# Choosing experts after the down-projection instead of before it, in a small vision layer with a dense mixture of experts

## The chip, the cores and the metric

One core of a Trainium2 chip runs the whole layer in one launch. The metric is the device time in microseconds of one execution; before is the median of three runs. Engines are named as in the profile: PE is TensorE (with PEld for its weight loads), DVE is VectorE, ACT is ScalarE, POOL is GpSimd, SP is SyncE.

## The reference, cut to what matters

Patches of 32 images become 16 tokens of width 64 each. A layer norm, a landmark attention with an iterated pseudo-inverse and a residual follow, and then a second layer norm and the mixture of experts with 8 experts, 64 to 128 to 64, of which two are chosen per token. Both chosen experts count with weight one.

```python
gate_scores = x @ Wg + bg
_, idx = jax.lax.top_k(gate_scores, 2)
mask = jax.nn.one_hot(idx, 8, dtype=x.dtype).sum(axis=-2)          # 0 or 1 per token and expert
h = jax.nn.gelu(jnp.einsum('td,edh->teh', x, W1) + b1[None], approximate=False)
y = jnp.einsum('teh,ehd->ted', h, W2) + b2[None]
out = jnp.einsum('ted,te->td', y, mask)
```

The mask is linear in the sum, so it can be applied to `h`, ahead of the down-projection, or to `y`, behind it.

## The kernel before

Each image is 17 rows: one row stands for the padding of the attention, 16 are tokens. Seven images make a tile of 119 rows, and there are five tiles, the last with four images (68 rows). All engines run their own instruction streams, written out by hand, and meet through semaphores; each engine works strictly in its written order.

The kernel has three parts. First a pipeline over the tiles embeds, normalises, projects, scores and builds the attention matrices (to about 50 us). DVE does some constants in it: `other_constants`, between its step 0 and 1, copies a one-hot table `onehot` and three scaled identities. Then six iterations of the pseudo-inverse run over all tiles (to about 125 us), small fp16 matmuls on TensorE. Last comes the tail, a software pipeline over steps `s` from 1 to 6, in which step `s` works on the attention of tile `s-1` and on the experts of tile `s-2`.

TensorE's order in step `s` of the tail is: `gates(s-2)`, `attention(s-1)`, the first half of the up-projection `up(s-2, 0)` (four experts), `turn_picks(s-2)` (transposes the 0/1 picks), `up(s-2, 1)`, `picks(s-2)`, in step 3 the last `mix_of`, `turn_z(s-1)` (transposes the normalised rows of the next tile), and `down(s-2)`. `picks` broadcasts the transposed picks over the 128 hidden rows with eight one-hot matmuls, into PSUM banks 6 and 7. `down` starts with the bias product (`pickT` by `b2`) and adds eight experts onto it in one PSUM group of 64 columns.

DVE's order in step `s` is: `choose(s-2)` (reads the gates, ranks the experts, writes `pick`), `attention_out(s-1)` and `normalise_h2(s-1)` (with a power on POOL between them), `pick_hidden(s-2, half)` for both halves (the GELU's result times the broadcast picks), `mix_out` and `spread_mix` in early steps, and `result(s-2)` (one add, PSUM to SBUF), whose output SP then stores. ACT does `gelu(s-2, 0)`, `pick_out(s-2)` (copies the turned picks to SBUF twice, as bf16 and as fp32), `gelu(s-2, 1)`, `spread_mix`, and `z_out(s-1)`.

Turned z, the gates, the turned picks share PSUM bank 3 (`B_MISC`), one after the other.

Of the kernel before, what the change touches and what calls it, by code (L numbers as in the profile page):

```python
# [28 lines left out]
BF16 = mybir.dt.bfloat16  # L29
F16 = mybir.dt.float16  # L30
ALU = mybir.AluOpType
# [9 lines left out]
D = 64  # L41
# [3 lines left out]
EXPERTS = 8  # L45
# [29 lines left out]
def vit_layer(nc, x_in, p128_in, p65_in, p119_in, b2_in, cst_in, out):  # L75
    with ExitStack() as ctx:
# [94 lines left out]
        pickT = sb("pickT", [128, 2, RMAX])  # L171
        pickTb = sb("pickTb", [128, 2, RMAX], BF16)
        onehot = sb("onehot", [128, EXPERTS, HIDDEN], BF16)
        hid = sb("hid", [HIDDEN, 2, EXPERTS, RMAX])
        hidm = sb("hidm", [HIDDEN, 2, EXPERTS, RMAX])

# [14 lines left out]
        def B_MIX(t): return t % 2  # L191
        def B_FFN(t): return t % 2
        B_ATT, B_MISC, B_UP, B_PICK = 2, 3, 4, 6

# [13 lines left out]
        mix_done, att_done, zt_done, gate_done = (sem(n) for n in ("mix_done", "att_done", "zt_done", "gate_done"))  # L208
        up_done, pickT_done, pickb_done, ffn_done = (sem(n) for n in (
            "up_done", "pickT_done", "pickb_done", "ffn_done"))  # L210

# [15 lines left out]
        h2_read, arg2_ready, zn_ready = sem("h2_read"), sem("arg2_ready"), sem("zn_ready")  # L227
        gate_read, pick_ready, pickT_ready, hidm_ready, res_ready = (sem(n) for n in (
            "gate_read", "pick_ready", "pickT_ready", "hidm_ready", "res_ready"))

# [30 lines left out]
        def by_image(ap):  # L261
# [10 lines left out]
                 ("bd", bd[:, 0:TILES - 1, :, :, RMAX:], 0.0), ("bd", bd[:, TILES - 1, :, :, R[-1]:], 0.0),  # L272
                 ("b2", b2[:], 0.0), ("pickT", pickT[:], 0.0), ("pickTb", pickTb[:], 0.0),
                 ("zT", zT[D:, :, :], 0.0), ("zT", zT[D:D + 1, :, :], 1.0),
# [26 lines left out]
        def _(pool):  # L301
# [11 lines left out]

            group_ends = [filled("pickTb"), filled("zT"), len(fills)]
            for n in range(group_ends[0]):
# [34 lines left out]
        def _(act):  # L350
# [158 lines left out]
            def gelu(t, half):  # L509
                act.wait_ge(up_done, 2 * t + half + 1)  # L510
                if t >= 2 and half == 0:
                    act.wait_ge(hidm_ready, 2 * (t - 1))
                nc.scalar.activation(hid[:, t % 2, 4 * half:4 * half + 4, 0:R[t]],  # L513
                                     bank(B_UP + half, HIDDEN, 4 * R[t]).rearrange("p (e n) -> p e n", e=4),
                                     ACT.Gelu).then_inc(hid_ready, 1)

            def pick_out(t):
                p = t % 2
                act.wait_ge(pickT_done, t + 1)
                if t >= 2:  # L520
                    act.wait_ge(ffn_done, t - 1)
                src = bank(B_MISC, EXPERTS, R[t])
                nc.scalar.copy(pickTb[0:EXPERTS, p, 0:R[t]], src).then_inc(pickT_ready, 1)
                nc.scalar.copy(pickT[0:EXPERTS, p, 0:R[t]], src).then_inc(pickT_ready, 1)

# [19 lines left out]
        def _(dve):  # L545
# [22 lines left out]
            def other_constants():  # L568
                nc.vector.tensor_copy(onehot[:, :, :],
                                      ident[:, 0:EXPERTS][:, :, None].broadcast_to([128, EXPERTS, HIDDEN])).then_inc(setup_done, 1)  # L570
                for n, factor in enumerate((-3.5 * S, 2.75 * S, -3.375 * S)):
                    ts(times[:, n, :], ident, factor, None, ALU.mult).then_inc(setup_done, 1)
# [212 lines left out]

            def pick_hidden(t, half):
                p = t % 2
                dve.wait_ge(pickb_done, 2 * t + half + 1)
                dve.wait_ge(hid_ready, 2 * t + half + 1)
                if t >= 2:  # L790
                    dve.wait_ge(ffn_done, t - 1)
                tt(hidm[:, p, 4 * half:4 * half + 4, 0:R[t]], hid[:, p, 4 * half:4 * half + 4, 0:R[t]],  # L792
                   bank(B_PICK + half, HIDDEN, 4 * R[t]).rearrange("p (e n) -> p e n", e=4), ALU.mult
                   ).then_inc(hidm_ready, 1)

            def result(t):
                r = slice(0, R[t])
                dve.wait_ge(ffn_done, t + 1)
                tt(res[r, t, :], h2[r, t, :], bank(B_FFN(t), R[t], D), ALU.add).then_inc(res_ready, 1)

# [5 lines left out]
            for s in range(1, TILES + 2):  # L806
                if s >= 2:
                    choose(s - 2)
                if s <= TILES:
                    attention_out(s - 1)  # L810
                    normalise_h2(s - 1)
                if s >= 2:
                    pick_hidden(s - 2, 0)
                    pick_hidden(s - 2, 1)
                if s + 1 < TILES:
                    mix_out(s + 1)
                    spread_mix(s + 1)
                if s >= 2:
                    result(s - 2)

        @block.tensor
        def _(pe):
# [146 lines left out]

            pe.wait_ge(setup_done, 8)  # L970

# [32 lines left out]
            def mix_of(t):  # L1004
# [3 lines left out]
                if t >= 2:  # L1008
                    pe.wait_ge(mix_ready, t - 1)
                if t >= 4:  # L1010
                    pe.wait_ge(res_ready, t - 3)
                for k in range(HEADS):
# [15 lines left out]
            def turn_z(t):  # L1028
                pe.wait_ge(zn_ready, t + 1)
                if t >= 1:  # L1030
                    pe.wait_ge(pickT_ready, 2 * t)
                nc.tensor.transpose(bank(B_MISC, D, R[t]), zn[0:R[t], t, :], ident[0:R[t], 0:R[t]]
                                    ).then_inc(zt_done, 1)
# [22 lines left out]

            def picks(t):
                pe.wait_ge(pickT_ready, 2 * t + 1)
                for half in range(2):
                    if t >= 1:  # L1060
                        pe.wait_ge(hidm_ready, 2 * (t - 1) + half + 1)
                    for k in range(4):
                        last = mm(ps[:, B_PICK + half, k * R[t]:(k + 1) * R[t]], onehot[:, 4 * half + k, :],  # L1063
                                  pickTb[:, t % 2, 0:R[t]], start=True, stop=True)
                    last.then_inc(pickb_done, 1)

            def down(t):

                out = bank(B_FFN(t), R[t], D)
                pe.wait_ge(mix_ready, min(t + 3, TILES))  # L1070
                pe.wait_ge(pickT_ready, 2 * t + 2)
                mm(out, pickT[:, t % 2, 0:R[t]], b2[:, :], start=True, stop=False)
                for k in range(EXPERTS):
                    if k % 4 == 0:
                        pe.wait_ge(hidm_ready, 2 * t + k // 4 + 1)
                    last = mm(out, hidm[:, t % 2, k, 0:R[t]], w2[:, k, :], start=False, stop=(k == EXPERTS - 1))  # L1076
                last.then_inc(ffn_done, 1)
# [7 lines left out]
            for s in range(1, TILES + 2):  # L1085
# [6 lines left out]
                if s >= 2:  # L1092
                    up(s - 2, 0)
                    turn_picks(s - 2)
                    up(s - 2, 1)
                    picks(s - 2)
                for t in range(2, TILES):
# [91 lines left out]
```

## Time and profile before

| | |
|---|---|
| median of three runs | 175.07 us (174.85 to 175.11) |
| the profiled execution | 174.01 us |
| its span, first to last instruction | 172.2 us |
| busy: PE, PEld | 154.9 us (90%), 137.8 us (80%) |
| busy: DVE, ACT, POOL | 124.6 us (72%), 103.6 us (60%), 19.9 us (12%) |
| mean granted TensorE clock | 0.711 of full speed |

The busy times are shares of the span, averages over parts that have different limits. Matmuls are pipelined and their ends are modelled, so the time from one start to the next says more than a busy share. In a row of the timeline, merged instructions have their first start, their common length, and in brackets the idle time of the engine ahead of them and what ended it.

### The profile page before, as it was taken

The page shows a single profiled execution, that of the slowest core. Times are in us where ns is not written, and L with a number is a line of the kernel's source. Part 1 is how long each engine was busy: PE and PEld are TensorE (multiplying, and loading weights), DVE is VectorE, ACT ScalarE, POOL GpSimd, SP SyncE. Part 2 cuts the span into 40 slices and gives each one's busy share as a digit, 9 for nine tenths or more (in the row PEclk, how much of TensorE's full clock was granted, in tenths as well). Part 3 has the DMA queues.
Part 4 walks back from the last instruction along what each step waited for, and adds up shares of the span by engine and source line. Part 5 has one row for each costly group of instructions (what it writes and reads, how often), then busy time and mean ns, then how long its engine had stood idle before and what let it go on. Part 6 is the DMA issues. An engine that isn't in the chain of part 4 may idle for free.

```text
span 172.2 us, 7034 instructions
## 1 busy us (share of the span) xinstructions
PE 154.9 (90%) x2980; PEld 137.8 (80%) x2980; DVE 124.6 (72%) x332; ACT 103.6 (60%) x289; POOL 19.9 (12%) x41
## 2 busy tenths in 40 slices
PE   6869798989458999999999999999969699999984
PEld 2457566645246999999999999999959699999984
DVE  0327999978859998979889799789782525665642
ACT  3026449458339998889889789789783213313310
POOL 8846230500000000000000000000001010101100
PEclk9999999999755555555555555555555557999999
DMA  5991000000000000000000000000000000000000
GB/s 140 340 255 30 0 6 0 4 0 2 4 0 4 4 4 0 0 0 0 0 0 0 0 0 0 0 0 0 0 0 6 0 0 4 7 11 0 7 7 8
DMA packets 2315, 3.62 MB, mean 21 GB/s; under 512 B 902, under 2 KB 1277, under 8 KB 2302
## 3 DMA queue, kind: packets, MB, share of 16 engines
q1 hardware_dynamic: 1808, 2.63, 5.8%
q10 hardware_dynamic: 494, 0.80, 1.5%
q8 instruction: 10, 0.16, 0.4%
q14 instruction: 3, 0.02, 0.0%
HBM read 3.30 MB, written 0.14 MB: 20 GB/s over the span
## 4 chain that ended last, share of the span: by engine, by line
PE 69%; DVE 16%; DMA 4%; ACT 4%; issue 3%; ACTq 1%; POOL 1%; DVEq 0%; POOLq 0%
PE ps L985 29%; PE ps L976 12%; PE ps L1024 7%; PE ps L1048 6%; PE ps L1076 5%; DMA p<-p_dram 4%; DVE score L604 2%; DVE bd L256 2%; PE ps L898 2%; PE ps L830 2%; ACT mixbd L505 1%; PE ps L850 1%; PE ps L1063 1%; DVE hidm L792 1%; ACT kT L384 1%
## 5 line engine op out<-in xcount | busy, mean ns | idle before, releaser
L985 PEld LDWEIGHTS ps<-x,bd 119*128 119x128 f16 (+1 forms) x960 | 31.3, 106 | 1.7 <-DVE bd L256 1.5
L985 PE MATMUL ps<-x,bd 119*128 119x17 f16 (+1 forms) x960 | 31.4, 177 | 0.8 <-DVE bd L256 0.7
L985 PEld LDWEIGHTS ps<-q,qbd 119*128 119x128 f16 (+1 forms) x960 | 31.9, 107 | 0.0
L985 PE MATMUL ps<-q,qbd 119*128 119x17 f16 (+1 forms) x960 | 31.6, 177 | 0.0
L405 ACT ACTIVATE bd<-x,cst 119x272 f16<-119x272 f16 (+1 forms) x63 | 30.5, 529 | 0.2 <-DVE x L684 0.2
L256 DVE TENSOR_TENSOR bd<-x,blocks 119x1360 f16<-119x1360 f16 (+1 forms) x35 | 29.3, 840 | 0.0
L405 ACT ACTIVATE qbd<-q,cst 119x272 f16<-119x272 f16 (+1 forms) x54 | 26.2, 531 | 0.0
L256 DVE TENSOR_TENSOR qbd<-q,blocks 119x1360 f16<-119x1360 f16 (+1 forms) x30 | 25.2, 840 | 0.0
L976 PE MATMUL ps<-x,times 119*128 119x136 f16 (+1 forms) x120 | 23.3, 298 | 1.4 <-DVE x L684 1.4
L513 ACT ACTIVATE hid<-ps 128x476 f32<-128x476 f32 (+1 forms) x10 | 5.3, 534 | 22.2 <-PE ps L1048 22.2
L346 POOL TENSOR_TENSOR rstd<-powarg,exponent 119x1 f32<-119x1 f32 (+1 forms) x5 | 2.8, 551 | 126.3 <-DVE powarg L760 126.3
L690 DVE SCALAR_TENSOR_TENSOR x<-ps,x 119x136 f16<-119x136 f32 (+1 forms) x30 | 8.9, 297 | 6.6 <-ACT x L460 6.6
L1024 PE MATMUL ps<-v,mixbd 119*119 119x64 f32 (+1 forms) x80 | 11.8, 317 | 1.7 <-ACT mixbd L505 1.7
L976 PE MATMUL ps<-q,times 119*128 119x136 f16 (+1 forms) x60 | 13.0, 321 | 0.0
L1024 PEld LDWEIGHTS ps<-v,mixbd 119*119 119x119 f32 (+1 forms) x80 | 11.2, 230 | 1.7 <-issue 1.7
L460 ACT ACTIVATE x<-ps 119x136 f16<-119x136 f32 (+1 forms) x30 | 8.4, 282 | 6.8 <-PE ps L985 6.7
L1048 PE MATMUL ps<-zT,p 128*128 128x119 f32 (+1 forms) x80 | 12.4, 307 | 0.0
L1048 PEld LDWEIGHTS ps<-zT,p 128*128 128x128 f32 x80 | 11.4, 220 | 0.1
L700 DVE SCALAR_TENSOR_TENSOR q<-ps,q 119x136 f16<-119x136 f32 (+1 forms) x30 | 8.9, 296 | 1.4 <-ACT q L470 1.3
L1076 PE MATMUL ps<-p,hidm 128*119 128x64 f32 (+1 forms) x80 | 8.9, 265 | 0.8 <-DVE hidm L792 0.8
L470 ACT ACTIVATE q<-ps 119x136 f16<-119x136 f32 (+1 forms) x30 | 8.4, 279 | 2.0 <-PE ps L985 2.0
L1076 PEld LDWEIGHTS ps<-p,hidm 128*119 128x119 f32 (+1 forms) x80 | 8.2, 179 | 1.2 <-DVE hidm L792 1.2
(129 smaller groups left out, 238.8 us busy)
## 6 DMA issues: line engine op xcount, KB each, us to landing
x_sb<-x_l_dram SPq DMA_DIRECT2D x4, 357.0 KB, 6.9
p<-p_dram SPq DMA_DIRECT2D x2, 256.0 KB, 9.1
p<-p_dram ACTq DMA_DIRECT2D x1, 320.0 KB, 7.6
cst<-cst_dram ACTq DMA_DIRECT2D x1, 303.5 KB, 4.5
x_sb<-x_l_dram SPq DMA_DIRECT2D x1, 204.0 KB, 8.8
p<-p_dram SPq DMA_DIRECT2D x1, 192.0 KB, 2.6
p<-p_dram ACTq DMA_DIRECT2D x1, 130.5 KB, 6.5
out_dram<-res SPq DMA_DIRECT2D x4, 29.8 KB
```

The source lines that it names most:

```text
L256: return engine_tt(dst[r, t, :, :, 0:n * ROWS].rearrange("p s h (g c) -> p (s h) g c", c=ROWS), src[r, t].rearrange("p s h c -> p (s h) c" ...
L405: last = nc.scalar.activation(dst[r, t, :, :, ROWS * g:ROWS * g + ROWS].rearrange("p s h c -> p (s h) c"), src[r, t].rearrange("p s h c -> ...
L460: nc.scalar.activation(x16[r, t, 0], ps[r, B_ITER(t), C:2 * C].rearrange("p (h c) -> p h c", c=ROWS), ACT.Copy, scale=-0.25 / S).then_inc( ...
L470: nc.scalar.activation(q16[r, t, 0], ps[r, B_ITER(t), 0:C].rearrange("p (h c) -> p h c", c=ROWS), ACT.Copy, scale=1.0 / S).then_inc(qh_rea ...
L513: nc.scalar.activation(hid[:, t % 2, 4 * half:4 * half + 4, 0:R[t]], bank(B_UP + half, HIDDEN, 4 * R[t]).rearrange("p (e n) -> p e n", e=4 ...
L690: stt(x16[r, t, 1], ps[r, B_ITER(t), C:2 * C].rearrange("p (h c) -> p h c", c=ROWS), -0.25 / S, x16[r, t, 0], ALU.mult, ALU.subtract).then ...
L700: stt(q16[r, t, 1], ps[r, B_ITER(t), 0:C].rearrange("p (h c) -> p h c", c=ROWS), 1.0 / S, q16[r, t, 0], ALU.mult, ALU.subtract).then_inc(q ...
L976: mm(ps[:, B_ITER(t), at:at + C], times[r, n, :], parts[r, t, i].rearrange("p h c -> p (h c)"), start=(start and i == 0), stop=False)
L985: last = mm(ps[:, B_ITER(t), at + k * ROWS:at + (k + 1) * ROWS], spread_parts[r, t, i, k, :], parts[r, t, j, k, :], start=False, stop=(k = ...
L1024: last = mm(bank(B_ATT, R[t], D), mixbd[r, p, k, 0:R[t]], v[r, t, k * D:(k + 1) * D], start=(k == 0), stop=(k == HEADS - 1))
L1048: last = mm(ps[:, B_UP + half, k * R[t]:(k + 1) * R[t]], w1[:, 4 * half + k, :], zT[:, t, 0:R[t]], start=True, stop=True)
L1076: last = mm(out, hidm[:, t % 2, k, 0:R[t]], w2[:, k, :], start=False, stop=(k == EXPERTS - 1))
```

## The change

The 0/1 picks are no longer broadcast over the hidden rows and multiplied into the GELU's result. The down-projection takes the unmasked hidden layer; its eight products stand side by side in one PSUM bank (8 experts of 64 columns), no longer added up there. DVE then multiplies these 512 columns by the row's picks and sums over the experts, in `result`. The bias product stays on TensorE, in `bias`, moves to where `picks` stood, writes bank 3, and DVE adds it to `h2` in `add_bias`. `turn_z` of the next tile waits for that add, since it writes the same bank. The buffers `pickTb`, `onehot` and `hidm` go, with the fill of the first on POOL and the one-hot cast on DVE; ACT copies the turned picks once. `down` writes banks 6 and 7 in turn.

```diff
-        def B_FFN(t): return t % 2
-        B_ATT, B_MISC, B_UP, B_PICK = 2, 3, 4, 6
+        def B_FFN(t): return 6 + t % 2
+        B_ATT, B_MISC, B_UP = 2, 3, 4
...
-                 ("b2", b2[:], 0.0), ("pickT", pickT[:], 0.0), ("pickTb", pickTb[:], 0.0),
+                 ("b2", b2[:], 0.0), ("pickT", pickT[:], 0.0),
...
             def pick_out(t):
                 p = t % 2
                 act.wait_ge(pickT_done, t + 1)
                 if t >= 2:
-                    act.wait_ge(ffn_done, t - 1)
-                src = bank(B_MISC, EXPERTS, R[t])
-                nc.scalar.copy(pickTb[0:EXPERTS, p, 0:R[t]], src).then_inc(pickT_ready, 1)
-                nc.scalar.copy(pickT[0:EXPERTS, p, 0:R[t]], src).then_inc(pickT_ready, 1)
+                    act.wait_ge(bias_done, t - 1)
+                nc.scalar.copy(pickT[0:EXPERTS, p, 0:R[t]], bank(B_MISC, EXPERTS, R[t])).then_inc(pickT_ready, 1)
...
             def other_constants():
-                nc.vector.tensor_copy(onehot[:, :, :],
-                                      ident[:, 0:EXPERTS][:, :, None].broadcast_to([128, EXPERTS, HIDDEN])).then_inc(setup_done, 1)
...
-            def pick_hidden(t, half):
-                p = t % 2
-                dve.wait_ge(pickb_done, 2 * t + half + 1)
-                dve.wait_ge(hid_ready, 2 * t + half + 1)
-                if t >= 2:
-                    dve.wait_ge(ffn_done, t - 1)
-                tt(hidm[:, p, 4 * half:4 * half + 4, 0:R[t]], hid[:, p, 4 * half:4 * half + 4, 0:R[t]],
-                   bank(B_PICK + half, HIDDEN, 4 * R[t]).rearrange("p (e n) -> p e n", e=4), ALU.mult
-                   ).then_inc(hidm_ready, 1)
+            def add_bias(t):
+                r = slice(0, R[t])
+                dve.wait_ge(bias_done, t + 1)
+                tt(h2[r, t, :], h2[r, t, :], bank(B_MISC, R[t], D), ALU.add).then_inc(bias_read, 1)
 
             def result(t):
                 r = slice(0, R[t])
                 dve.wait_ge(ffn_done, t + 1)
-                tt(res[r, t, :], h2[r, t, :], bank(B_FFN(t), R[t], D), ALU.add).then_inc(res_ready, 1)
+                tt(chosen[r], bank(B_FFN(t), R[t], EXPERTS * D).rearrange("p (e d) -> p e d", e=EXPERTS),
+                   pick[r, t, :, None].broadcast_to([R[t], EXPERTS, D]), ALU.mult).then_inc(chosen_ready, 1)
+                dve.wait_ge(chosen_ready, t + 1)
+                own(nc.vector.tensor_reduce(ffn[r, :], chosen[r].rearrange("p e d -> p d e"), AX, ALU.add))
+                dve.wait_ge(bias_read, t + 1)
+                tt(res[r, t, :], h2[r, t, :], ffn[r, :], ALU.add).then_inc(res_ready, 1)
...
                 if s >= 2:
-                    pick_hidden(s - 2, 0)
-                    pick_hidden(s - 2, 1)
+                    add_bias(s - 2)
...
             def turn_z(t):
                 pe.wait_ge(zn_ready, t + 1)
                 if t >= 1:
-                    pe.wait_ge(pickT_ready, 2 * t)
+                    pe.wait_ge(bias_read, t)
...
-            def picks(t):
-                pe.wait_ge(pickT_ready, 2 * t + 1)
-                for half in range(2):
-                    if t >= 1:
-                        pe.wait_ge(hidm_ready, 2 * (t - 1) + half + 1)
-                    for k in range(4):
-                        last = mm(ps[:, B_PICK + half, k * R[t]:(k + 1) * R[t]], onehot[:, 4 * half + k, :],
-                                  pickTb[:, t % 2, 0:R[t]], start=True, stop=True)
-                    last.then_inc(pickb_done, 1)
+            def bias(t):
+                pe.wait_ge(pickT_ready, t + 1)
+                mm(bank(B_MISC, R[t], D), pickT[:, t % 2, 0:R[t]], b2[:, :], start=True, stop=True).then_inc(bias_done, 1)
 
             def down(t):
 
-                out = bank(B_FFN(t), R[t], D)
-                pe.wait_ge(mix_ready, min(t + 3, TILES))
-                pe.wait_ge(pickT_ready, 2 * t + 2)
-                mm(out, pickT[:, t % 2, 0:R[t]], b2[:, :], start=True, stop=False)
+                if t >= 2:
+                    pe.wait_ge(chosen_ready, t - 1)
                 for k in range(EXPERTS):
                     if k % 4 == 0:
-                        pe.wait_ge(hidm_ready, 2 * t + k // 4 + 1)
-                    last = mm(out, hidm[:, t % 2, k, 0:R[t]], w2[:, k, :], start=False, stop=(k == EXPERTS - 1))
+                        pe.wait_ge(hid_ready, 2 * t + k // 4 + 1)
+                    last = mm(ps[0:R[t], B_FFN(t), k * D:(k + 1) * D], hid[:, t % 2, k, 0:R[t]], w2[:, k, :],
+                              start=True, stop=True)
                 last.then_inc(ffn_done, 1)
...
-                    picks(s - 2)
+                    bias(s - 2)
```

A wait of `mix_of(4)` on `result(0)` goes as well, since the banks no longer collide, and `gelu` waits for `ffn_done` in place of the masks.

## Rows read from the trace of the kernel before

**Rows 1.** The page's chain that ended last, shares by engine.

```profile
PE 69%; DVE 16%; DMA 4%; ACT 4%; issue 3%; ACTq 1%; POOL 1%; DVEq 0%; POOLq 0%
```

**Rows 2.** Timeline, end of step 3 and step 4: start us, length us, engine, line.

```profile
151.20 1.83 PE L1076 MATMUL ps<-p,hidm 128*119 128x64 f32 x16
...
153.06 0.22 DVE L799 TENSOR_TENSOR res<-h,ps 119x64 f32<-119x64 f32 x1 [0.94 <-PE ps L1076]
153.23 0.17 DVE L773 COPY gate<-ps 119x8 f32<-119x8 f32 x1
...
154.40 0.17 DVE L784 TENSOR_SCALAR pick<-rank 119x8 f32<-119x8 f32 x1
...
154.94 0.22 DVE L757 TENSOR_TENSOR h<-base,ps 119x64 f32<-119x64 f32 x1 [0.37 <-PE ps L1024]
...
155.78 1.05 PE L1048 MATMUL ps<-zT,p 128*128 128x119 f32 x8
...
156.49 0.31 DVE L765 TENSOR_SCALAR zn<-h,moments,rstd 119x64 f32<-119x64 f32 x1 [0.66 <-POOL rstd L346]
...
157.20 0.33 PE L1072 MATMUL ps<-b,pickT 128*119 128x64 f32 x2
...
157.79 1.88 PE L1076 MATMUL ps<-p,hidm 128*119 128x64 f32 x16 [0.27 <-DVE hidm L792]
```

**Rows 3.** Timeline, end of step 5 and step 6.

```profile
163.75 1.88 PE L1076 MATMUL ps<-p,hidm 128*119 128x64 f32 x16 [0.25 <-DVE hidm L792]
...
166.96 0.17 DVE L784 TENSOR_SCALAR pick<-rank 68x8 f32<-68x8 f32 x1
...
167.18 0.22 PE L1054 MATMUL ps<-cst,pick 68*8 68x68 f32 x1 [0.53 <-DVE pick L784]
...
167.24 1.06 PE L1048 MATMUL ps<-zT,p 128*128 128x68 f32 x8
...
168.96 1.20 PE L1076 MATMUL ps<-p,hidm 128*68 128x64 f32 x16 [0.26 <-DVE hidm L792]
170.19 0.22 DVE L799 TENSOR_TENSOR res<-h,ps 68x64 f32<-68x64 f32 x1 [0.93 <-PE ps L1076]
```

**Rows 4.** Groups by line and shape: busy us, mean ns of one, idle before.

```profile
L604 DVE TENSOR_REDUCE score<-ps 119x68 f32<-119x476 f32 x8 | 5.0, 646 | 1.0 <-PE ps L898 0.9
...
L792 DVE TENSOR_TENSOR hidm<-hid,ps 128x476 f32<-128x476 f32 x8 | 4.8, 647 | 2.9 <-PE ps L1063 2.8
...
L622 DVE TENSOR_TENSOR e<-e,rz 119x136 f32<-119x136 f32 x4 | 1.2, 300 | 0.1
...
L792 DVE TENSOR_TENSOR hidm<-hid,ps 128x272 f32<-128x272 f32 x2 | 0.8, 439 | 1.3 <-PE ps L1063 1.3
```

**Rows 5.** Timeline, a strided SBUF read of DVE in the first part.

```profile
47.09 0.17 DVE L643 TENSOR_SCALAR colw<-colw 7x32 f32<-7x32 f32 x1
```

**Rows 6.** Timeline of the first part, around the one-hot cast.

```profile
8.05 0.53 POOL L305 MEMSET pickTb<- 128x238 bf16 x1
...
14.81 0.83 DVE L569 CAST onehot<-cst 128x1024 bf16<-128x1024 f32 x1
...
16.63 0.96 PE L898 MATMUL ps<-kT,qT 128*119 128x476 f32 x2
...
17.52 1.20 DVE L604 TENSOR_REDUCE score<-ps 119x68 f32<-119x476 f32 x2
```

**Rows 7.** Stretches: window, its us, busy by engine, PEclk, DMA share, GB/s.

```profile
144.25:144.35 0.10, 0.10 (x3) 0.10 (x2) 0.10 (x2) 0.00 (x0) 0.00 (x0) 0.50 0.00 0
...
144.40:144.50 0.10, 0.10 (x3) 0.10 (x3) 0.10 (x1) 0.00 (x0) 0.00 (x0) 1.00 0.00 0
```

**Rows 8.** Timeline, TensorE in steps 2 and 3: attention, down, attention.

```profile
135.59 3.44 PE L1024 MATMUL ps<-v,mixbd 119*119 119x64 f32 x16
...
143.88 2.09 PE L1076 MATMUL ps<-p,hidm 128*119 128x64 f32 x16
...
146.05 1.86 PE L1024 MATMUL ps<-v,mixbd 119*119 119x64 f32 x16
```

More of the change, by code:

```diff
@@ L171, in vit_layer @@
         pickT = sb("pickT", [128, 2, RMAX])
-        pickTb = sb("pickTb", [128, 2, RMAX], BF16)
-        onehot = sb("onehot", [128, EXPERTS, HIDDEN], BF16)
         hid = sb("hid", [HIDDEN, 2, EXPERTS, RMAX])
-        hidm = sb("hidm", [HIDDEN, 2, EXPERTS, RMAX])
+        chosen = sb("chosen", [RMAX, EXPERTS, D])
+        ffn = sb("ffn", [RMAX, D])
         ps = ctx.enter_context(nc.psum_tensor("ps", [128, 8, 512], F32))
@@ L208, in vit_layer @@
         mix_done, att_done, zt_done, gate_done = (sem(n) for n in ("mix_done", "att_done", "zt_done", "gate_done"))
-        up_done, pickT_done, pickb_done, ffn_done = (sem(n) for n in (
-            "up_done", "pickT_done", "pickb_done", "ffn_done"))
+        up_done, pickT_done, bias_done, ffn_done = (sem(n) for n in (
+            "up_done", "pickT_done", "bias_done", "ffn_done"))
         dve_step = sem("dve_step")
@@ L227, in vit_layer @@
         h2_read, arg2_ready, zn_ready = sem("h2_read"), sem("arg2_ready"), sem("zn_ready")
-        gate_read, pick_ready, pickT_ready, hidm_ready, res_ready = (sem(n) for n in (
-            "gate_read", "pick_ready", "pickT_ready", "hidm_ready", "res_ready"))
+        gate_read, pick_ready, pickT_ready, bias_read, chosen_ready, res_ready = (sem(n) for n in (
+            "gate_read", "pick_ready", "pickT_ready", "bias_read", "chosen_ready", "res_ready"))
         wvo_ready, xnT_ready, qk_ready, v_ready, e_ready = (sem(n) for n in (
@@ L311, in rstd_of @@
                                         ALU.pow).then_inc(rstd_ready, 1)
-            group_ends = [filled("pickTb"), filled("zT"), len(fills)]
+            group_ends = [filled("pickT"), filled("zT"), len(fills)]
             for n in range(group_ends[0]):
@@ L511, in gelu @@
                 if t >= 2 and half == 0:
-                    act.wait_ge(hidm_ready, 2 * (t - 1))
+                    act.wait_ge(ffn_done, t - 1)
                 nc.scalar.activation(hid[:, t % 2, 4 * half:4 * half + 4, 0:R[t]],
@@ L968, in _ @@
             pe.wait_ge(pool_setup, filled("qbd"))
-            pe.wait_ge(setup_done, 8)
+            pe.wait_ge(setup_done, 7)
             def times_unit(t, at, n, parts, start):
@@ L1009, in mix_of @@
                     pe.wait_ge(mix_ready, t - 1)
-                if t >= 4:
-                    pe.wait_ge(res_ready, t - 3)
                 for k in range(HEADS):
```

## Prediction, made before the change was run

> **What bounds the kernel now.** I read the page's chain first: TensorE carries 69% of it, DVE 16% [rows 1]. Then I followed the chain through the last 35 us, where the change works, in the timeline. There TensorE runs one step per tile: gates, attention of the next tile, up-projection in two halves with the turned picks between, picks, turned z, down-projection ("down"). I measure a step from the end of the down before it, E. Step 4 has E at 153.03 (151.20+1.83) and its own down ends at 159.67, 6.64 later [rows 2]. TensorE is idle in it for 0.27 us, behind the masked hidden layer on DVE; DVE has gaps, and its short result op (0.22) lets the choice of the next tile begin 0.20 after E and its picks be ready 1.54 after E [rows 2]. So in steps 2 to 5 TensorE's order sets the time and DVE follows. Step 6 has no attention to fill TensorE: there the picks (ready 167.13, 1.50 after E=165.63) set the start of the second up half at 167.24, and the result ends at 170.41, 4.78 after E [rows 3].
>
> **What the change removes.** Per step, (a) eight picks matmuls: the gap from the end of up (156.83) to the bias product (157.20), 0.37 [rows 2]; (b) the two masks on DVE, 0.647 each [rows 4], and TensorE's wait on them, 0.27; (c) one ScalarE copy, behind work. At the start, (d) the one-hot cast, 0.83 on DVE, and a POOL fill. The fill I cost at nothing: the first TensorE work after it waits for a weight transfer (the chain's 4% of DMA [rows 1]); without that cover it is worth at most its own 0.53 [rows 6].
>
> **What (d) is worth.** The cast starts at 14.81 and DVE goes straight on; the first score reduction starts at 17.52, on work already finished by TensorE [rows 6]. With 0.83 less, DVE reaches it by 16.7. The second half of the scores is finished by TensorE only at 17.59 (16.63+0.96) [rows 6], so the second reduction starts at 17.62, not 18.07 (17.52+1.20, less its own 0.65). That makes the gain 0.45; its ends are 0 and 0.83. All later tiles hang on this DVE chain through ScalarE's exponentials, so I carry it to the end.
>
> **What it adds.** The result grows to three dependent DVE ops. The multiply reads 512 PSUM columns: the mask took 0.647 at 476 and 0.439 at 272, 1.02 ns per column, so 0.684; a broadcast operand costs nothing extra (0.300 at 136 columns) [rows 4]. The reduction: 0.646 at 476 from PSUM, so 0.683 at 512 [rows 4]. The add stays 0.22. With 0.03 between them, as from TensorE's end 153.03 to DVE's start 153.06 [rows 2], the sum is 1.65 against 0.22: +1.43, five times. Below 1.43 I see no reason (no pass is fused); above, the reduction reads SBUF at a stride of 64 elements, which no row shows at such width. The nearest strided SBUF read took 0.17 for 32 elements at a stride of 17 [rows 5]: about the fixed part of any DVE op, so I charge no extra; the other end is a doubled rate, +0.53. The Trainium skill (Advanced Engine Details and Errata, SBUF Cachelines) states that accesses which each hit a different 16-byte line pay a penalty; this read does so at every element, and by that rule the higher end would hold.
>
> The bias product moves ahead of turned z, into the shared bank, and turned z now waits until DVE has added it (0.22). Behind turned z on TensorE stands down. On DVE the bias add is queued behind choice, attention's output and normalisation, so all of these are now in front of down.
>
> **The sum, step by step.** Step 4: the choice starts 1.63 after E, picks are ready at 1.54+1.43=2.97, the turned picks start at 3.02 (0.05 as from 167.13 to 167.18 [rows 3]), the second up half at 3.12 instead of 2.75 (155.78), ending at 4.17; bias product to 4.40 (0.33, overlapping) [rows 2]. DVE's attention output no longer waits for attention but for the choice: it starts at 2.88 and z is normalised 1.86 later (154.94 to 156.80), 4.74; bias added 4.87, turned z 4.92, down 5.02 (0.10 behind), end 6.87 with 1.85 [rows 2]. Against 6.64: +0.23. So the removed 0.37 and 0.27 are more than used up.
> Step 5: the same chain, 6.87, but its attention has only 68 rows, so TensorE now waits for the picks; before, down ended at 165.63, 5.96 after E=159.67 [rows 3]. +0.91.
> Step 3 has 32 small matmuls ahead of turned z: before, down started 5.23 after E=145.97 (151.20) [rows 2, 8]. DVE's chain would allow 5.02, and TensorE loses 0.37 of picks and gains 0.37 of delay: 0.
> Step 2 has no result in front of its choice. Picks go, bias and its round trip of 0.31 (0.03+0.22+0.05) come ahead: down some 0.2 to 0.3 earlier, mostly at the low clock: -0.2.
> Step 6: picks ready at 2.93, turned 2.98, second up half 3.04 to 4.10 (1.06); down may start at about 4.15 on the first half of the experts and needs the second GELU, which starts as up ends, only 0.6 later, half of its own 1.20; it ends at 5.35 [rows 3]. The result adds 0.03+1.65: 7.03, against 4.78: +2.25. The 1.43 counts twice here, once ahead of the choice and once at the very end, less what picks and masks no longer take.
> Tail: -0.2+0+0.23+0.91+2.25=+3.19. With -0.45: +2.75. On the profiled execution's own 174.01 (span 172.2 and 1.8 around it) that is 176.8; the median of the runs is 175.07, 1.06 above, and on it I forecast **177.8**.
>
> **Rivals.**
> *The clock comes up later.* The granted clock is 0.50 at 144.25 to 144.35 and 1.00 from 144.40 [rows 7], the lower (1.2 GHz) and upper (2.4 GHz) level; before it rose TensorE had been through up, the dense picks matmuls and the start of down. The change takes the picks out of that stretch and puts a stall in. If it stays at 0.50 until step 3's up: down 16 x 0.215 (3.44 over 16) instead of 2.09, +1.3; attention 3.44 instead of 1.86, +1.6; up, some 2.1 at 1.00 (twice 1.05), longer by the same 3.44/1.86, +1.8 [rows 2, 8]. Then 177.8+4.7=182.5. For it: the removed work lies just before the rise. Against: up alone is long. The Trainium skill (TensorE: Matmul & The Clock Gate, Part 1) states that half rate is the default and recent activity releases it; the rise behind TensorE's unbroken work agrees, and by that rule less work means a later rise.
> *The strided reduction costs double* (0.53 more): step 3 +0.33 (0.20 of slack), steps 4 and 5 +0.53 each, step 6 +1.06: 177.8+2.45=180.3.
> *The clock comes up earlier,* since the tail starts 0.45 sooner: half of what runs in between is saved. A rise 2.7 sooner gives -1.35, 176.4. It ends on the other side from a rise about 5.6 sooner, near 138.8, ahead of all of up: then some 175.0 or less. Against: TensorE was at work there before too, at 0.50 [rows 7, 8].
> *DVE's extra is hidden.* It decides where 1.43 shrinks to about 0.8: then picks in step 6 come 0.6 sooner and the tail is even with the -0.45. That would take multiply and reduction at 0.37 each, for which no fp32 row speaks [rows 4]; I fold it into the last chance.
>
> **Chances.** Forecast 0.62; clock later 0.14; reduction double 0.10; clock earlier, still slower 0.08; not slower, by clock or cheap DVE ops, 0.06. The range leaves out the first rival and the last: 176.0 (an earlier clock) to 181.0 (the double reduction with 0.7 for the early gain missing). The forecast's own range is 176.8 to 178.8. From the same cases: slower by over 0.2% 0.94, within 0.2% (what this measurement can tell) 0.02, faster 0.04.
>
> **What would show it.** Two DVE ops of 0.68 behind every down; the choice's first op 1.6 after E; in steps 5 and 6 TensorE idle before the turned picks, waiting for DVE; turned z waiting for the bias add; about 7 us from the last E to the result's end; the first score reduction near 16.7. Wrong if the reduction takes over 1 us, if the clock's rise moves by over 1 us, or if the iterations start other than about 0.45 sooner.

## The result, and the profile after

The changed kernel is slower: its ratio to the kernel before is 1.0246, interval 1.0221 to 1.027, which on 175.09 us is about 179.4. Four executions took 179.29, 179.48, 183.1 and 183.82; the last two ran at a lower mean clock and are left out of the ratio. The forecast was 177.8 with a range of 176.0 to 181.0: the sign and the range held, the size fell short (2.7 longer was forecast, 4.3 measured). The profiled execution took 179.48, span 177.7, against 174.01 and 172.2: 5.5 more, where the working gave 2.75.

The page's chain, to set beside [rows 1]:

```profile
PE 63%; DVE 19%; issue 7%; DMA 4%; ACT 4%; ACTq 1%; POOL 1%; POOLq 0%; DVEq 0%
```

TensorE has 6 points less of the chain, DVE 3 more and "issue" 4 more. Where they went is seen in the timeline (start us, length us, engine, line). First the end of step 3 and step 4, answering [rows 2]; E, the end of the down before, is 150.20+1.78=151.98:

```profile
150.20 1.78 PE L1060 MATMUL ps<-p,hid 128*119 128x64 f32 x16
...
152.02 0.69 DVE L789 TENSOR_TENSOR chosen<-ps,pick 119x512 f32<-119x512 f32 x1 [0.84 <-PE ps L1060]
152.75 1.04 DVE L792 TENSOR_REDUCE ffn<-chosen 119x64 f32<-119x512 f32 x1
...
153.82 0.22 DVE L794 TENSOR_TENSOR res<-h,ffn 119x64 f32<-119x64 f32 x1
153.96 0.16 DVE L768 COPY gate<-ps 119x8 f32<-119x8 f32 x1
...
155.36 0.27 PE L1046 MATMUL ps<-cst,pick 119*8 119x119 f32 x1 [0.56 <-DVE pick L779]
...
156.76 0.32 DVE L760 TENSOR_SCALAR zn<-h,moments,rstd 119x64 f32<-119x64 f32 x1 [0.66 <-POOL rstd L345]
156.99 0.22 DVE L784 TENSOR_TENSOR h<-h,ps 119x64 f32<-119x64 f32 x1
...
157.35 0.26 PE L1024 MATMUL ps<-cst,zn 119*64 119x119 f32 x1 [0.67 <-DVE h L784]
157.47 1.85 PE L1060 MATMUL ps<-p,hid 128*119 128x64 f32 x16
```

Three DVE ops stand between E and the choice's first op, which starts 1.98 after E (153.96), where it was 0.20. TensorE, which waited 0.27 us in this step before, now waits 0.56 ahead of the turned picks and 0.67 ahead of turned z, in brackets with DVE as the releaser. Down ends at 159.32, 7.34 after E.

Then the end of step 5 and step 6, answering [rows 3]; E is 166.72:

```profile
164.87 1.85 PE L1060 MATMUL ps<-p,hid 128*119 128x64 f32 x16
...
170.05 0.22 PE L1046 MATMUL ps<-cst,pick 68*8 68x68 f32 x1 [2.31 <-DVE pick L779]
170.11 1.78 PE L1040 MATMUL ps<-zT,p 128*128 128x68 f32 x8
...
171.90 1.96 PE L1060 MATMUL ps<-p,hid 128*68 128x64 f32 x16
173.90 0.69 DVE L789 TENSOR_TENSOR chosen<-ps,pick 68x512 f32<-68x512 f32 x1 [1.53 <-PE ps L1060]
174.62 1.01 DVE L792 TENSOR_REDUCE ffn<-chosen 68x64 f32<-68x512 f32 x1
175.66 0.22 DVE L794 TENSOR_TENSOR res<-h,ffn 68x64 f32<-68x64 f32 x1
```

Two things are new. TensorE waits 2.31 for the picks (0.53 before). And the same second half of up takes 1.78 instead of 1.06, down 1.96 instead of 1.20 [rows 3]. The stretches (window, its us, busy by engine, PEclk, DMA share, GB/s) show the lower clock there:

```profile
142.90:142.94 0.04, 0.04 (x1) 0.04 (x2) 0.04 (x1) 0.04 (x1) 0.00 (x0) 0.50 0.00 0
142.94:143.00 0.06, 0.06 (x2) 0.06 (x2) 0.06 (x1) 0.06 (x1) 0.00 (x0) 0.99 0.00 0
...
154.00:157.00 3.00, 2.12 (x19) 1.80 (x17) 2.10 (x13) 1.26 (x3) 0.55 (x1) 1.00 0.05 10
...
160.00:163.00 3.00, 2.96 (x19) 2.68 (x18) 2.76 (x11) 0.32 (x1) 0.00 (x0) 0.50 0.05 10
...
169.00:170.40 1.40, 0.35 (x4) 0.35 (x4) 0.89 (x5) 0.09 (x1) 0.00 (x0) 0.95 0.10 22
170.40:172.00 1.60, 1.60 (x10) 1.60 (x11) 0.00 (x0) 0.19 (x2) 0.00 (x0) 0.50 0.00 0
```

The clock rises at 142.94, 1.4 earlier than before [rows 7], and then falls back twice, from its upper level (2.4 GHz) to the lower (1.2): behind step 4, in which TensorE was busy 2.12 of 3.00 us, and again as step 6's second up half begins, behind its 2.31 us wait.

The new operations, grouped by line and shape (busy us, mean ns, idle before), to set beside [rows 4]:

```profile
L792 DVE TENSOR_REDUCE ffn<-chosen 119x64 f32<-119x512 f32 x4 | 4.1, 1028 | 0.1
L789 DVE TENSOR_TENSOR chosen<-ps,pick 119x512 f32<-119x512 f32 x4 | 2.8, 692 | 6.3 <-PE ps L1060 6.3
```

The multiply is as costed (0.684). The reduction is not: 1.028 against 0.683.

The first part, answering [rows 6], with the tail's first attention (128.32 before). Ahead of it stands TensorE's first product on the weights, in the kernel before and then in the changed one:

```profile
9.98 1.08 PE L837 MATMUL ps<-p 128*64 128x256 f32 x4 [1.38 <-DMA p<-p_dram]
```

```profile
9.79 1.08 PE L831 MATMUL ps<-p 128*64 128x256 f32 x4 [0.74 <-DMA p<-p_dram]
...
14.17 0.71 DVE L586 TENSOR_SCALAR xc<-h,moments,rstd 119x64 f32<-119x64 f32 x1 [0.88 <-POOL rstd L309]
...
16.73 1.36 DVE L599 TENSOR_REDUCE score<-ps 119x68 f32<-119x476 f32 x2
...
127.68 3.43 PE L1016 MATMUL ps<-v,mixbd 119*119 119x64 f32 x16 [1.66 <-ACT mixbd L504]
```

The first score reduction starts at 16.73 (forecast near 16.7), and the tail 0.64 earlier. Of that, 0.19 is there already at tile 1's normalisation (14.17; 14.36 before). It came with the weights' transfer: the product that waits for it starts 0.19 earlier, and the normalisation follows 4.38 later in both. From there to the first attention it is 113.51 against 113.96, so 0.45 arises where the cast was.

Both kernels, part by part (us; parts as in the prediction):

```
part                        before   after   change   forecast
up to the first attention   128.32  127.68    -0.64    -0.45
step 2, to the end of down   17.65   17.06    -0.59    -0.2
step 3                        7.06    7.24    +0.18     0
step 4                        6.64    7.34    +0.70    +0.23
step 5                        5.96    7.40    +1.44    +0.91
step 6, to the result's end   4.78    9.16    +4.38    +2.25
sum                                           +5.47    +2.74
```

### The profile page after: what moved, and what is told of

It reads as the page before. It is cut to its first block, busy times and chain, and to the rows that moved or that the text cites. A ratio compares the mean times of both kernels' runs of the same rounds, so it can differ in the third digit from the quotient of the medians.

```text
span 177.7 us, 6940 instructions
## 1 busy us (share of the span) xinstructions
PE 156.3 (88%) x2940; PEld 138.4 (78%) x2940; DVE 127.6 (72%) x336; ACT 103.2 (58%) x284; POOL 19.0 (11%) x40
## 4 chain that ended last, share of the span: by engine, by line
PE 63%; DVE 19%; issue 7%; DMA 4%; ACT 4%; ACTq 1%; POOL 1%; POOLq 0%; DVEq 0%
PE ps L979 28%; PE ps L970 12%; DMA p<-p_dram 4%; PE ps L1060 4%; PE ps L1016 4%; PE ps L1040 3%; PE ps L892 3%; DVE ffn L792 2%; DVE bd L255 2%; DVE score L599 2%; PE ps L844 2%; DVE chosen L789 2%; PE ps L824 2%; ACT mixbd L504 1%; PE ps L878 1%
## 5 line engine op out<-in xcount | busy, mean ns | idle before, releaser
L1040 PE MATMUL ps<-zT,p 128*128 128x119 f32 (+1 forms) x80 | 14.4, 340 | 0.0
L1040 PEld LDWEIGHTS ps<-zT,p 128*128 128x128 f32 x80 | 13.3, 251 | 0.1
L844 PEld LDWEIGHTS ps<-p,x_sb 128*119 128x119 f32 (+1 forms) x60 | 6.9, 188 | 3.1 <-DMA x_sb<-x_l_dram 1.6
L1060 PE MATMUL ps<-p,hid 128*119 128x64 f32 (+1 forms) x80 | 9.2, 277 | 0.0
```

The source lines that it names most:

```text
L844: last = mm(bank(B_EMB, R[t], D), x_tile(t, c), tokw[:, c, :], start=(c == 0), stop=(c == CHUNKS - 1))
L1040: last = mm(ps[:, B_UP + half, k * R[t]:(k + 1) * R[t]], w1[:, 4 * half + k, :], zT[:, t, 0:R[t]], start=True, stop=True)
L1060: last = mm(ps[0:R[t], B_FFN(t), k * D:(k + 1) * D], hid[:, t % 2, k, 0:R[t]], w2[:, k, :], start=True, stop=True)
```

## Experiments

They ran on two chips, each beside the kernel before there: the stride, the clock, the cast put back and the result out of the way on one (median before 173.63), the others on the second (173.34). A ratio is to the kernel before on the same chip; steps and parts are read from the one profiled execution of each.

**The reduction's stride.** `chosen` is laid out so that the reduction reads SBUF in order; the multiply then writes it at a stride.

```diff
-        chosen = sb("chosen", [RMAX, EXPERTS, D])
+        chosen = sb("chosen", [RMAX, D, EXPERTS])
-                tt(chosen[r], bank(B_FFN(t), ...
+                tt(chosen[r].rearrange("p d e -> p e d"), bank(B_FFN(t), ...
-                own(nc.vector.tensor_reduce(ffn[r, :], chosen[r].rearrange("p e d -> p d e"), AX, ALU.add))
+                own(nc.vector.tensor_reduce(ffn[r, :], chosen[r], AX, ALU.add))
```

> The changed kernel, with the products of the multiply stored expert-innermost, so that the reduction reads SBUF without a stride and the multiply writes it with one. Theory (the strided SBUF read costs the reduction 0.34 us): the reduction goes from 1.03 to 0.68 us, the multiply stays near 0.69; each of steps 3 to 5 shortens by up to 0.34 and step 6 by 0.68, some 1.5 us in all, around 178. Rival (the reduction is slow for another reason, such as its 64 results): it stays at 1.03 us and the time does not move. Second rival (strided writes cost as much as strided reads): the multiply goes up to 1.03 and nothing is gained.

Ratio 1.0295 (1.0203 to 1.0386). The groups by line and shape:

```profile
L789 DVE TENSOR_TENSOR chosen<-ps,pick 119x512 f32<-119x512 f32 x4 | 4.4, 1090 | 7.8 <-PE ps L1060 7.8
L792 DVE TENSOR_REDUCE ffn<-chosen 119x64 f32<-119x512 f32 x4 | 2.7, 686 | 0.1
```

Read in order, the reduction takes 0.686, the 0.683 of the working: its excess was the stride. But the multiply now takes 1.090: the strided write costs 0.40, and nothing is gained, as the second rival had it.

**The clock.** TensorE's waits ahead of the turned picks and turned z are filled with extra matmuls, into a free PSUM bank that nothing reads.

```diff
+            def fill_idle(n):
+                pe.wait_ge(mix_ready, 4)
+                r = slice(0, RMAX)
+                for _ in range(n):
+                    mm(ps[:, 1, :], times[r, 0, :], bd[r, 0].rearrange("p s h c -> p (s h c)")[:, 0:512],
+                       start=True, stop=True)
...
                     up(s - 2, 0)
+                    if s >= 3:
+                        fill_idle({3: 2, 4: 2, 5: 5, 6: 9}[s])
                     turn_picks(s - 2)
...
+                if s in (4, 5):
+                    fill_idle(2)
                 if s <= TILES:
                     turn_z(s - 1)
```

> The changed kernel with dummy matmuls (512 columns, fp16, into an unused PSUM bank) on TensorE where it idles for DVE: 2, 2, 5 and 9 of them ahead of the turned picks of steps 3 to 6, 2 ahead of turned z in steps 4 and 5. Theory (the stalls make the granted clock fall, and the low clock lengthens step 6): the clock stays at 1.00 from its rise at about 143 us to the end of TensorE's work, the second up half of step 6 goes from 1.78 back to about 1.06 us and the down from 1.96 to 1.20, step 6 from 9.15 to about 7.7, the whole to about 177.8. Rival (the falls come whatever TensorE does in its gaps): the stretches at 0.50 stay and the time does not fall.

Median 178.03 (177.33 to 179.41), ratio 1.0234 (1.0147 to 1.0321), span 176.1. Two of the stretches, and step 6 in the timeline:

```profile
160.00:163.00 3.00, 2.85 (x25) 1.99 (x24) 2.74 (x11) 0.60 (x2) 0.00 (x0) 1.00 0.05 10
...
169.00:172.00 3.00, 2.62 (x29) 2.11 (x28) 1.00 (x5) 0.61 (x2) 0.00 (x0) 1.00 0.05 10
```

```profile
167.45 2.11 PE L1069 MATMUL ps<-bd,times 119*128 119x512 f16 x9
...
170.00 1.06 PE L1040 MATMUL ps<-zT,p 128*128 128x68 f32 x8
...
171.01 1.24 PE L1060 MATMUL ps<-p,hid 128*68 128x64 f32 x16
```

The clock stays at 1.00 to the end; the second up half is back at 1.06, down at 1.24. Step 6 takes 7.67 (166.60 to 174.27) against 9.16, although the turned picks start no sooner (3.34 after E; 3.33 in the changed kernel): the lower clock cost it 1.49. Less two reductions' excess (0.345 each) step 6 is 6.98, near the forecast's 7.03. As a time the ratio does not tell this kernel from the changed one (1.0246); the reading rests on the timeline. The Trainium skill (TensorE: Matmul & The Clock Gate, Part 1) states that the clock follows how busy TensorE has been recently; this pair of runs agrees.

**The changed kernel again, as it is,** to see whether the fall comes back, and where.

> The changed kernel itself, unedited, on the same chip as the kernels sent with it. If the granted clock of its steps 4 to 6 varies from execution to execution, its times scatter over some 4 us (179 to 183 before), while the kernel before stays within about 2 us; if the first scatter was chance, it is as tight as the kernel before.

Profiled execution 179.22, span 177.4; ratio 1.0391 (1.0283 to 1.0498). Stretches and timeline:

```profile
160.00:163.00 3.00, 1.32 (x11) 1.19 (x11) 2.11 (x11) 1.38 (x3) 0.55 (x1) 1.00 0.05 10
...
166.00:169.00 3.00, 2.17 (x12) 1.98 (x11) 2.59 (x7) 0.40 (x1) 0.00 (x0) 0.50 0.00 0
```

```profile
163.31 2.92 PE L1060 MATMUL ps<-p,hid 128*119 128x64 f32 x16
```

Here the clock lasts through most of step 5, falls within its down (2.92 instead of 1.85) and stays at 0.50 to the end, which makes step 5 8.38 long and step 6 9.39. So the fall recurs, and step 6 is at the lower level again; the place of the first fall differs. Nor is the rise fixed: here the clock rose at about 140.0, 2.9 earlier than in the first profile of this same kernel, and step 2 took 16.21 instead of 17.06.

The six executions took 179.22 to 183.58, a scatter of 4.4 as expected if the clock varies; 22 of the 23 of the kernel before lay within 2.4 (172.96 to 175.33), the last at 176.64. Only one of the six has a trace, so that the clock made the scatter is likely, but not shown. On 175.07 this ratio would give about 181.9, above the range of the forecast.

**The cast.** It is put back into the changed kernel, on DVE, into a buffer that nothing reads. It ran once.

```diff
             def other_constants():
+                nc.vector.tensor_copy(onehot[:, :, :],
+                                      ident[:, 0:EXPERTS][:, :, None].broadcast_to([128, EXPERTS, HIDDEN])).then_inc(setup_done, 1)
```

> The changed kernel with the one-hot cast put back on DVE, into a buffer nothing reads. Theory (the cast is the whole early gain, as bounded by the second half of the scores): attention of the tail starts 0.45 us later than in the changed kernel, at about 128.1 us. Rivals: the full 0.83 (128.5), or nothing (127.7).

179.22, span 177.4. Its timeline:

```profile
13.87 0.71 DVE L589 TENSOR_SCALAR xc<-h,moments,rstd 119x64 f32<-119x64 f32 x1 [0.89 <-POOL rstd L310]
...
127.95 3.43 PE L1019 MATMUL ps<-v,mixbd 119*119 119x64 f32 x16 [1.66 <-ACT mixbd L505]
```

From tile 1's normalisation to the first attention: 114.08, against 113.51 in the changed kernel. The cast is worth 0.57 here, 0.45 between the first two profiles.

The tail of this kernel is that of the changed one, and two of its stretches bear on the clock:

```profile
163.00:166.00 3.00, 2.36 (x24) 2.23 (x22) 0.47 (x3) 0.78 (x2) 0.55 (x1) 1.00 0.00 0
...
169.00:172.00 3.00, 2.43 (x15) 2.43 (x16) 0.64 (x3) 0.60 (x2) 0.00 (x0) 0.50 0.05 10
```

Here the clock held through step 5, which took 7.30, and fell at about 168.7, within the 2.31 us wait of step 6; step 6 took 9.37. With step 5 at 7.40 in the changed kernel's first profile, the first fall there cost only some 0.1: TensorE would have waited for DVE in that step anyway.

**The cast taken out of the kernel before,** by moving it to POOL, with a semaphore of its own.

```diff
-                nc.vector.tensor_copy(onehot[:, :, :], ...).then_inc(setup_done, 1)
...
+            pool.wait_ge(cst_loaded, 16)
+            nc.gpsimd.tensor_copy(onehot[:, :, :], ...).then_inc(onehot_done, 1)
             for t in range(TILES):
```

> The kernel before the change with one edit: the one-hot cast runs on POOL after its early work, off DVE. Theory (the early gain of the change is the cast's place on DVE's path, not the way in which experts are chosen): the tail's first attention starts 0.45 us earlier after the second tile's normalisation than in the kernel before (113.5 instead of 114.0 us), and the time is 0.45 us or 0.25% shorter. Rival (the early gain comes from elsewhere): 114.0 and no difference.

Median 173.95 (172.66 to 176.29), ratio 0.9999 (0.9955 to 1.0044): inconclusive as a time. The timeline settles the step:

```profile
13.85 0.71 DVE L592 TENSOR_SCALAR xc<-h,moments,rstd 119x64 f32<-119x64 f32 x1 [0.89 <-POOL rstd L310]
...
127.37 3.43 PE L1026 MATMUL ps<-v,mixbd 119*119 119x64 f32 x16 [1.66 <-ACT mixbd L508]
```

113.52, 0.44 less than before, as in all kernels without the cast on DVE (113.51 to 113.64). The same trace shows one thing more. With picks and masks still in place, the clock rose at about 141.35, not at 144.4, and step 2 took 17.10 (127.37 to 144.47), against 17.65 in the first profile of the kernel before and 17.06 in the changed one.

**The result out of the way.** The changed kernel's three result ops of a tile are queued behind the next tile's choice, attention output, normalisation and bias add; in step 6 tile 3's result comes behind the last choice. DVE's work is the same.

```diff
                 if s >= 2:
                     choose(s - 2)
+                if s == TILES + 1:
+                    result(s - 3)
...
-                if s >= 2:
-                    result(s - 2)
+                if 3 <= s <= TILES:
+                    result(s - 3)
+            result(TILES - 1)
```

> The changed kernel with one thing moved on DVE: the result of a tile goes behind the choice, attention's output, the normalisation and the bias add of the next step (in step 6 behind the choice). Theory (the longer result costs because choice and normalisation are queued behind it on DVE): steps 3 to 5 fall from 7.24, 7.34 and 7.40 to about 6.7, 6.3 and 5.7, step 6 from 9.15 to about 6, with the clock at 1.00 throughout; the whole to about 173. Rival (DVE has simply too much work, whatever the order): steps 3 to 5 stay above 7 and the time within 1 us of the changed kernel's 179.4.

Median 173.89 (172.12 to 174.28), ratio 0.9978 (0.9937 to 1.0019), span 171.3: no measurable difference from the kernel before. Steps 3 to 6 take 6.56, 6.42, 5.81 and 5.83, where the changed kernel has 7.24, 7.34, 7.40 and 9.16. Step 6:

```profile
164.93 0.17 DVE L779 TENSOR_SCALAR pick<-rank 68x8 f32<-68x8 f32 x1
...
165.15 0.22 PE L1049 MATMUL ps<-cst,pick 68*8 68x68 f32 x1 [0.48 <-DVE pick L779]
165.21 1.06 PE L1043 MATMUL ps<-zT,p 128*128 128x68 f32 x8
...
166.23 1.24 PE L1063 MATMUL ps<-p,hid 128*68 128x64 f32 x16
```

The wait for the picks is 0.48 instead of 2.31, and up and down run at the upper clock without any fill. So the slowdown was the place of the new ops in DVE's queue and not their amount alone: with the same ops, 1.03 us reduction included, the kernel is level with the one before. It is level on balance. Steps 3 to 5 are together 0.87 shorter than before (7.06, 6.64 and 5.96), since the picks and masks are gone, and step 6, at whose end the last result still stands, is 1.05 longer (4.78 before).

**The stride on the PSUM side.** As the run before, and the multiply reads PSUM in the reduction's order, 64 elements apart, and writes SBUF in order.

```diff
-        chosen = sb("chosen", [RMAX, EXPERTS, D])
+        chosen = sb("chosen", [RMAX, D, EXPERTS])
...
-  bank(...).rearrange("p (e d) -> p e d", e=EXPERTS), pick[r, t, :, None].broadcast_to([R[t], EXPERTS, D])
+  bank(...).rearrange("p (e d) -> p d e", e=EXPERTS), pick[r, t, None, :].broadcast_to([R[t], D, EXPERTS])
...
-                own(nc.vector.tensor_reduce(ffn[r, :], chosen[r].rearrange("p e d -> p d e"), AX, ALU.add))
+                own(nc.vector.tensor_reduce(ffn[r, :], chosen[r], AX, ALU.add))
```

> The kernel with the deferred result, with the stride moved into the PSUM read of the multiply: it reads the 512 columns expert-innermost and writes SBUF without a stride, and the reduction reads without one. Theory (strided SBUF access costs 0.34 to 0.40 us on 512 elements, a strided PSUM read nothing): multiply and reduction both at 0.69; only the last result is on the path, so 0.35 us less than the deferred kernel (span 171.3): about 170.9. Rival (a stride of 64 costs in PSUM too): the multiply takes over 1 us and nothing is gained.

Median 172.26, ratio 0.9917 (0.9873 to 0.9961). The groups:

```profile
L792 DVE TENSOR_REDUCE ffn<-chosen 119x64 f32<-119x512 f32 x4 | 2.7, 686 | 0.1
L789 DVE TENSOR_TENSOR chosen<-ps,pick 119x512 f32<-119x512 f32 x4 | 2.7, 682 | 0.0
```

Neither pays for the stride. Step 6 takes 5.50 instead of 5.83: the one reduction that still stands at the end of the chain. The span is 0.9 shorter than in the run before; besides these 0.33, 0.31 lie in step 2, where the clock rose earlier (about 141.8; 143.15 there), which is not the stride's doing.

**Turned z past the bias add, and a shorter step 6.** On top of the run before, from tile 1 on the bias product has a PSUM bank of its own, so turned z of tiles 2 to 4 no longer waits for DVE to have read it; in step 6 both up halves go ahead of the turned picks, ScalarE's second GELU ahead of its copy of them, and the bias product stands between the halves of down.

```diff
+        def B_BIAS(t): return 1 if t else B_MISC
...
-                    pe.wait_ge(bias_read, t)
+                    pe.wait_ge(pickT_ready, t)
+                if t == 1:
+                    pe.wait_ge(bias_read, 1)
...
+                    if k == 4 and t == TILES - 1:
+                        bias(t)
...
-                    turn_picks(s - 2)
-                    up(s - 2, 1)
-                    bias(s - 2)
+                    if s <= TILES:
+                        turn_picks(s - 2)
+                        up(s - 2, 1)
+                        bias(s - 2)
+                    else:
+                        up(s - 2, 1)
+                        turn_picks(s - 2)
```

> The kernel before this one in the list with two more things: in step 6 the second up half goes ahead of the turned picks and the bias product between the halves of the down-projection; and from tile 1 on the bias product has a PSUM bank of its own, so that turned z does not wait for the bias add. Theory (TensorE's wait for the picks sets step 6, and the wait of turned z for the bias add costs 0.2 in steps 4 and 5): step 6 from about 5.5 to 5.0, steps 4 and 5 0.2 shorter each, 0.8 us in all, span about 170.1. Rival (z's normalisation is as late as the bias add): steps 4 and 5 stay, and only step 6 shortens.

Median 170.78 (170.39 to 172.39), ratio 0.9856 (0.9792 to 0.992), span 168.6: 1.4% faster than the kernel before. In the run before, the timeline of step 4 has the round trip:

```profile
154.45 0.31 DVE L760 TENSOR_SCALAR zn<-h,moments,rstd 119x64 f32<-119x64 f32 x1 [0.66 <-POOL rstd L345]
...
154.61 0.37 PE L1054 MATMUL ps<-b,pickT 128*119 128x64 f32 x2
...
155.02 0.22 DVE L784 TENSOR_TENSOR h<-h,ps 119x64 f32<-119x64 f32 x1 [0.25 <-PE ps L1054]
...
155.38 0.26 PE L1027 MATMUL ps<-cst,zn 119*64 119x119 f32 x1 [0.41 <-DVE h L784]
```

Turned z starts 0.62 after z is normalised (154.76), held by the bias product and the add. In this run it starts 0.05 after (z is ready at 154.12+0.32=154.44):

```profile
154.12 0.32 DVE L764 TENSOR_SCALAR zn<-h,moments,rstd 119x64 f32<-119x64 f32 x1 [0.67 <-POOL rstd L346]
...
154.28 0.37 PE L1063 MATMUL ps<-b,pickT 128*119 128x64 f32 x2
...
154.49 0.29 PE L1033 MATMUL ps<-cst,zn 119*64 119x119 f32 x1
```

Steps 4, 5 and 6 are 0.59, 0.42 and 0.49 shorter, 1.5 where 0.8 was expected.

## Why the prediction was right, and where it was wrong

*What bounds the kernel, and the sign: right.* The forecast was that DVE's result, in front of the choice, would take TensorE's place as what sets the steps. The choice's first op starts 1.98 after E in step 4 (forecast 1.63), TensorE waits for DVE ahead of the turned picks from step 3 on, and the deferred result takes the slowdown away.

*The early gain (0.45): right.* 0.45 between the two profiles, 0.57 and 0.44 in the two runs on the cast. The further 0.19 is the weights' transfer, whose product started between 9.07 and 9.98 over all ten traces, at 9.47 in a kernel with the POOL fill and at 9.48 in one without. So the fill at nothing stands, for the reason that the forecast gave, and nothing ties the 0.19 to the change.

*The multiply (0.684): right,* 0.692. *The reduction (0.683): a term that failed for its size,* 1.028. It was priced from the score reduction [rows 4], which reads PSUM, at a stride of 17 elements as its line 604 has it, and carried over to a strided read of SBUF. The small strided SBUF read [rows 5] was taken for evidence of no extra cost, though at 32 elements that row (0.17) is nearly all fixed time, as a DVE op on a single element takes 0.15 in the same trace, and it couldn't show one. The Trainium skill (Advanced Engine Details and Errata, SBUF Cachelines) states a penalty where each access hits a different line; the trace agrees, with +0.345. That is two thirds of the +0.53 that the rival charged. By the rival's own account, with its 0.20 of slack in step 3, +0.345 makes the total 1.5 higher, not 2.45.

*Step 2 (-0.2): near, the rest of its change the clock's place.* It was -0.59 between the two profiles. The clock rose at 142.94, not at 144.40, and down ran at the upper level throughout, 1.78 instead of 2.09 [rows 8], which is 0.31 of the 0.39 missed. But the place of the rise was luck: counted from the first attention it came 16.0 after it in the kernel before and 15.3 in the changed one, but 12.9 in the repeat and 14.0 in the kernel before with its cast moved. That last kernel gives an estimate of what the change alone is worth: between the run with the cast put back (rise 13.4 after the first attention, step 2 16.43) and the one with the PSUM stride (14.2; 16.84), the changed tail would take some 16.7 with the rise at 14.0, where it took 17.10. So a gain of some 0.4 is the change's, by this estimate, and the remainder goes with the rise. The first rival, that the picks' removal would delay the rise, did not come: without picks it lay between 140.0 and 143.2 in eight traces, with them at 144.4 and 141.35. The third, an earlier rise, came about in part.

*Steps 3, 4 and 5 (0, +0.23, +0.91): right in mechanism, each short.* In steps 4 and 5 the missing 0.47 and 0.53 are mostly the reduction's 0.345 and the way from the bias add back to turned z: in step 4 it starts 0.14 after the add's end (156.99+0.22 to 157.35), where 0.05 had been taken. In step 5 the first fall of the clock adds some 0.1. In step 3 down starts 5.46 after E, as DVE's chain of 5.02 plus the first two would have it; it has overtaken TensorE's 5.23.

*Step 6 (+2.25): the step that failed.* It was +4.38. 0.69 of the 2.13 missed is the reduction, twice, as the forecast's own account of the two places has it. 1.48 is the clock: up's second half +0.72, down +0.76. The forecast charged TensorE's waits with their length alone, and took the matmuls behind them at the durations of before. It did weigh the clock, but only when it would first rise, not whether it would stay up in a tail in which TensorE stands still for DVE; no rival had that. The run with the waits filled shows that the 1.49 goes when they are filled, though the picks come no sooner. Taken together: 2.25+0.69+1.48=4.42.

*The forecast's own signs of being wrong.* It named three, and two came: the reduction took over 1 us, and the clock's rise moved by 1.46. The third came near: the tail started 0.64 sooner, 0.45 of it for the cast.

*The range held in part by luck.* The range's top, 181.0, was for a reduction at double cost and no early gain. Neither came; the clock's fall in step 6, which no rival had, filled part of that room. In the repeat the same kernel was 3.9% slower, which would lie above the range.

*What stays open.* When the clock rises, falls and comes back differs between profiles of the same kernel. Where it had held into step 6, it fell in the wait of 2.31 us or right behind it; which of the shorter waits brings down the first fall no run tells. So the cost of the falls is itself not a fixed term: 1.6 in steps 5 and 6 of the first profile and 2.8 in the repeat, each against the filled run.

## What to carry to other kernels

Before work is added to the end of a step, look at what is queued behind it on its engine: here the same three DVE ops made the kernel 2.5% slower (3.9% in the repeat) ahead of the choice and no slower that could be measured behind it. A wait that TensorE newly gets may have to be charged twice, for its length and for the matmuls behind it at the lower clock: here the lower clock cost 1.49 in step 6, where those matmuls were what the end waited for, and some 0.1 in step 5 of the same execution. Before a part's change is put down to an edit, look whether the clock rose at the same place: here step 2 differed by 0.85 between two profiles of one kernel. Where data must be read across its layout, the cheap side is to be measured: here the stride was free on the PSUM read and cost 0.35 to 0.40 on either SBUF access.

## What the runs showed of the hardware that was not expected

- DVE on 512 fp32 elements per partition: 0.69 with every access in order; 1.03 with an SBUF read at a stride of 64 elements; 1.09 with an SBUF write at a stride of 8; 0.68 with a PSUM read at a stride of 64. The Trainium skill (Advanced Engine Details and Errata, PSUM Cachelines) states that accesses which aren't contiguous slow matmuls; on DVE's read no such cost shows. The score reduction of the kernel before, 0.646 for 476 elements read from PSUM at a stride of 17 [rows 4], had said the same.
- TensorE's granted clock can fall in the midst of a kernel: to 0.50 from about 160.0 to 163.4 behind a step with no single wait over 0.67 us, and again from about 170.25 behind one of 2.31. Its rise in the tail lay anywhere between about 140.0 and 144.4 in the ten traces, and 2.9 apart in two of the same kernel.
- The 0.22 us bias add between two TensorE instructions cost steps 4 and 5 0.59 and 0.42: turned z stood behind the product's end (154.61+0.37), 0.04 to the add, the add, and 0.14 back to TensorE.
